# Fewer bf16 weight tiles written back in the first pass of a transformer block, the rest read as floats again and copied later

**Profile.** One profiled execution on the slowest core, in us unless ns is written; L12 is line 12 of the kernel. 1 busy time (PEld: TensorE's weight loads), 2 busy tenths in 40 slices (PEclk: granted clock), 3 DMA queues, 4 the chain that ended last, 5 costly groups with the idle time before them and its releaser, 6 DMA issues.

```text
span 5301.2 us, 90554 instructions; the slowest of 8 cores (5252.9 to 5301.2 us)
## 1 busy us (share of the span) xinstructions
PE 4902.8 (92%) x32147; PEld 2921.1 (55%) x32514; DVE 2063.3 (39%) x4611; ACT 1369.6 (26%) x3377; POOL 680.3 (13%) x1236
## 2 busy tenths in 40 slices
PE   5778899999998799999999999998999999999993
PEld 3333344455543344468886444447888644588841
DVE  2222222577766423234443333223444204664333
ACT  2221111543310011166442011139655301000000
POOL 1112233100000122300000032310000130000000
PEclk8999999999999899999999999999999999999996
DMA  9999987799899977743334586752333457685554
GB/s 183 194 195 163 159 195 208 186 215 211 210 211 225 244 225 213 209 111 109 107 107 132 165 270 197 216 159 84 97 97 97 116 153 230 202 262 166 152 145 142
DMA packets 394616, 922.84 MB, mean 174 GB/s; under 512 B 43203, under 2 KB 129348, under 8 KB 372676
## 3 DMA queue, kind: packets, MB, share of 16 engines
q0 software_dynamic: 123648, 411.12, 34.4%
q1 hardware_dynamic: 270532, 505.90, 32.5%
HBM read 828.77 MB, written 224.40 MB: 199 GB/s over the span
## 4 chain that ended last, share of the span: by engine, by line
PE 75%; DMA 15%; ACT 3%; DVE 2%; issue 2%; DVEq 1%; POOL 0%; SPq 0%; another core or an unknown queue 0%; ACTq 0%; POOLq 0%
PE pb L886 21%; PE pb L842 14%; PE pb L812 13%; PE pb L988 11%; PE pb L926 7%; PE pb L726 4%; DMA ring<-wq 3%; DMA big<-k 3%; DMA wqb<-ring 3%; PE pb L761 3%; DMA ring<-wob 2%; ACT tmp L1485 2%; DMA ring<-wo 1%; ACT big L1460 1%; DMA big<-x 1%
## 5 line engine op out<-in xcount | busy, mean ns | idle before, releaser
L886 PE MATMUL pb<-big,ring 128*128 128x256 bf16 x10752 | 1323.4, 273 | 14.7 <-ACT tmp L1566 2.9
L1485 ACT ACTIVATE tmp<-pb,eb_sb 128x64 bf16<-128x64 f32 (+4 forms) x2720 | 1004.7, 501 | 999.4 <-DVE pb L1218 549.0
L886 PEld LDWEIGHTS pb<-big,ring 128*128 128x128 fp8e4 x10752 | 1048.8, 98 | 196.4 <-issue 6.5
L812 PE MATMUL pb<-big,ring 128*128 128x512 bf16 x4224 | 943.6, 382 | 79.2 <-DMA ring<-wq 70.5
L842 PE MATMUL pb<-ring,big 128*128 128x512 bf16 x4008 | 906.5, 385 | 70.6 <-DMA ring<-wob 39.0
L812 PEld LDWEIGHTS pb<-big,ring 128*128 128x128 bf16 x4224 | 408.9, 98 | 566.2 <-issue 101.0
L842 PEld LDWEIGHTS pb<-ring,big 128*128 128x128 bf16 x4096 | 401.6, 99 | 570.7 <-issue 112.5
L988 PE MATMUL pb<-ring,big 128*128 128x512 fp8e4 x2688 | 597.3, 386 | 0.9 <-DVE tmp L1279 0.9
L726 PE MATMUL pb<-Vb,tmp 128*128 128x129 bf16 x4352 | 463.1, 220 | 36.3 <-ACT tmp L1485 23.0
L926 PE MATMUL pb<-big 128*128 128x512 bf16 x2021 | 480.7, 379 | 2.8
L603 POOL DMA_DIRECT2D ring<-wob x384 | 212.7, 560 | 1925.4 <-PE pb L988 766.3
(11 more groups left out here) (101 smaller groups left out, 2847.6 us busy)
## 6 DMA issues: line engine op xcount, KB each, us to landing
ring<-w SPq DMA_DIRECT2D x1008, 256.0 KB, 2.7
ring<-wqb POOLq DMA_DIRECT2D x408, 256.0 KB, 5.0
ring<-wob POOLq DMA_DIRECT2D x384, 256.0 KB, 5.4
w<-big SPq DMA_DIRECT2D x96, 640.0 KB, 9.0
xf<-x SPq DMA_DIRECT2D x50, 1024.0 KB, 10.3
big<-k POOLq DMA_DIRECT2D x96, 512.0 KB, 8.2
ring<-wq POOLq DMA_DIRECT2D x136, 256.0 KB, 13.9
wqb<-ring SPq DMA_DIRECT2D x136, 256.0 KB, 12.7
```

Source lines behind the costliest of these rows:

```text
L812: m = t.matmul(out, piece(n)[:, (c % 8) * 128:(c % 8 + 1) * 128], xn_moving(c), start=(c == 0), stop=(c == 31))
L886: m = t.matmul(half2(bk), piece8(n)[:, c * 128:(c + 1) * 128], op_moving(src, SLOT_OF[k], c), start=(c == 0 and k in (0, 1, 2, 6)), stop=( ...
L1485: m = s.activation(PT[:, g % 4, off:off + w], pb[S0 + g % 2][:, off:off + w], AF.Exp, bias=eb[:, col:col + 1], scale=SCALE)
```

**Old kernel.**

- time of two runs: 5287.77 and 5846.59 us
- profiled execution, its time: 5302.86 us
- its span, slowest core: 5301.2 us
- TensorE (PE) busy: 4902.8 us, 92%
- granted TensorE clock, mean of that core: 0.977
- software DMA queue: 411.12 MB, 34.4% of the 16 engines' span
- hardware DMA queues: 505.90 MB, 32.5%
- `("qkv", 0)`, the first pass: 68 to 443 us
- `("wo", 0)`: 443 to 702 us
- `("qkv", 1)`, the second pass: 702 to 960 us
- units recoded, first two layers and third layer: 966 to 1486 us and 1486 to 1749 us

**Task.**

```python
def attn(x, Wqkv, Wo):              # 32 query heads, one key/value head, d = 128
    qkv = x @ Wqkv                  # [B, 2048, 4096] @ [4096, 4096 + 256]
    scores = einsum('bqhd,bkd->bhqk', q, k) * d ** -0.5
    probs = softmax(where(causal, scores + alibi, -1e30))
    return einsum('bhqk,bkd->bqhd', probs, v).reshape(B, S, H) @ Wo

def conn_dense(k, x):               # k: boolean [4096, 4096]
    return x @ where(k, 1.0, -1.0)

def ei_dense(x, k, scale, p=0.8):   # the last 20% of the inputs times -4
    return scale * conn_dense(k, concat([x[..., :3277], -4.0 * x[..., 3277:]]))

def ffn(x, k0, s0, k1, s1, k2, s2):
    h = relu(s0 * conn_dense(k0, x)) * 2.0
    h = relu(ei_dense(h, k1, s1)) * 2.0
    return ei_dense(h, k2, s2)

x = x + layernorm(attn(layernorm(x), Wqkv, Wo))
x = x + layernorm(ffn(layernorm(x), k0, s0, k1, s1, k2, s2))
# x: [8, 2048, 4096] float32
```

**Modification.** Only the first 24 of the 34 tiles, in the order in which they are used, are written back in the first block. The other ten are read as floats from `wq` in the second block as well, and are copied from `wq` to `wqb` on the gpsimd queue, DRAM to DRAM, at units 4, 13, 22, ..., 85 of the 96. The third block's stage waits for these copies. `BACK`, the number of pieces whose write-back is waited for, falls from 136 to 96.

```diff
-BACK = BASE["wo", 0]
+BACK_TILES = 24
+BACK = 4 * BACK_TILES
...
+    sCpQ = sem("sCpQ")
...
                         if kind == "qkv":
-                            src = (wqb_h if i else wq_h)[QKV_ORDER[p]]
+                            plain = i == 0 or (i == 1 and p >= BACK_TILES)
+                            src = (wq_h if plain else wqb_h)[QKV_ORDER[p]]
...
                     if u % 3 == 2:
                         gp.dma_start(out=wob_h[u // 3], in_=wo_h[u // 3]
                                      ).then_inc(sCpO, 16)
+                    if u % 9 == 4 and u < 90:
+                        f = QKV_ORDER[BACK_TILES + u // 9]
+                        gp.dma_start(out=wqb_h[f], in_=wq_h[f]).then_inc(sCpQ, 16)
                 gp.wait_ge(sCpO, 16 * 32)
                 ring_load(("wo", 1))
+                gp.wait_ge(sCpQ, 16 * 10)
                 ring_load(("qkv", 2))
...
-                for p in range(34):
+                for p in range(BACK_TILES):
                     write_back(("qkv", 0), p)
                     if p == 5:
                         x_load(sy, (0, 1, 0))
```

**Predicted.** The prediction took the DMA engines, not TensorE, to set the pace where the change acts. Minus 22, plus 6, plus 2, plus 15 came to about 0 on 5288 to 5303 us, so it forecast 5293 us, range 5262 to 5328.

**After the run.** Slower: a run takes 0.99% more time than it did.

The change makes the kernel about 1% slower. It takes 5336.22 to 5349.64 us, against 5287.27 to 5293.96 us before. Some executions have the cores of one die at a lower granted clock and take longer; they are left out of every time given here, and in the experiments, where few executions had both dies at their usual clock, a time is that of the slowest core of a die at that clock, the median over such dies. The ratio is 1.0099, with a 95% interval of 1.0084 to 1.0114. The forecast, 5293 us with 5262 to 5328 as range, missed it on the slow side. The profiled execution took 5349.19 us; its slowest core, core 5, has a span of 5347.7 us.

The account below looks back on a forecast made before the run.

Parts of the forecast that it names:

- First pass: ten write-backs fewer save 22 us: End of the first query, key and value pass: ten tiles fall from 11.0 us to about 8.7, minus 22 us.
- Second pass: ten float tiles cost 6 us: Second pass, 7.6 us a tile: its last tiles become about as slow as the output projection's, plus 6 us.
- Seven copies in the first two recoded layers cost 2 us: Weight conversions, DMA share 0.89: seven copies of 5 to 7 us each against about 50 us free, plus 2 us.
- Three copies in the third layer cost 15 us: Third layer's weight conversions, DMA share 1.02: nothing is free, so three copies add 15 us.
- strongest way to the slow side: All ten copies delay conversion loads by 10 us or more, clock falls, second pass slows: 5410 us; slower by over 2%, 0.04.

Follow-up runs that it names:

- second profile: The changed kernel, unchanged, run again on another chip beside the kernel with copies in pairs: 5307.3 us against 5264.6 before there, ratio 1.0092.

**Why the prediction was wrong.**

**The main cause of the outcome is the ten copies.** They lengthened the stretch in which the feed-forward weights are recoded by 56 to 69 us (37 to 50 in its first two layers, 19 in the third), against 24 us gained in the first pass. With the copies left out, and the ten tiles read as floats in every block, the kernel took 19 us less than before, with the recoding at 545.7 and 263.0 us; with the copies alone added to the kernel before it took 80 us more.

The forecast was 5293 us with a range of 5262 to 5328 us, and no change of over 2%. The change did stay within 2%; the time lies above the range. Its steps, one by one:

**First pass: ten write-backs fewer save 22 us.** Right. The stage fell from 365.8 to 342.2 us, and TensorE's wait for float weights from 60 to 43 us (medians of the cores). The DMA share of the stage went from 1.03 to 0.99.

**Second pass: ten float tiles cost 6 us.** Wrong in size: 0 us, 248.2 us before and after. The share rose from 0.71 to 0.83 and had room; blocks 3 and 4 also kept their 248 us when they read the floats. The forecast measured a float tile by the first output projection, about 8 us a tile at a share of 0.90, and took that as this stage's coming pace. The loads only had to hold a pace of 7.3 us a tile, 248 us over 34; the 7.6 us that the forecast read came from a stretch that began 15 us before the stage.

**Seven copies in the first two recoded layers cost 2 us, since each takes 5 to 7 us of DMA time, 0.89 of that time is taken and about 50 us is free. This is the step that failed.** They cost 37 to 50 us. Two parts of it were wrong.

The first is the size of a copy. The forecast gave no rows for its 5 to 7 us. The DMA share times the length of these two layers is 483 us without copies and 538 to 572 us with the seven in their different forms, so 8 to 13 us a copy. That is an estimate from the profiles, and it includes what the transfers lose to each other when the engines are busy. Seven such copies take 56 to 89 us where about 62 us was free.

The second is that an average share was taken for room. The recoding works unit by unit with few buffers, three for the sums and four for the rest. On the core read a copy of 1 MB took 16.2 to 18.8 us from issue to landing, two units' time, and came one unit before a copy of the output projection's weights. A store with both in flight took 22 to 24 us to land at the median, in the two profiles of the changed kernel and in the one with the copies alone; with one in flight it took 10 to 11, and before 7. VectorE waited for such stores, 22 us in all at the median of the cores in one profile and 8 in the other, where before it had no such wait, and its waits for loads doubled from 40 to 82 us. It masks and scales for attention in the same order of work, so TensorE's waits for attention rose from 2.4 to 38.8 us in the first profile and to 29.1 us in the second. TensorE's granted clock in the stretch fell from 1.00 to 0.97 and it was busy 12.5 us longer for the same matmuls, a second price of the same gaps. The share was only 0.95, so time on the DMA engines was left over while the kernel waited.

The form of the copies accounts for about half of it. On the chip where the whole copies, alone, made these layers 39 us longer than in the kernel without copies, the same bytes in quarters of 32 rows made them 17 us longer, and whole copies spaced evenly among the others 21 us. In quarters the stretch was full, at a share of 1.01: 567 us of DMA work in 563 us. So their 17 us are what the added work costs by itself when nothing is left to fill. For the evenly spaced copies, at a share of 0.98, this is not shown, as they still touched each other. Copies issued in strict pairs gave 50 us without any wait of VectorE for a store, but with 62 us in long waits for loads instead of 18. So late stores are one way in which whole copies hurt and late loads another; no run separates their shares.

The Trainium skill, "DMA: Bandwidth & Descriptors", section "Queues, rings and completion order", states that each DMA engine takes turns between the queues that have work for it, a whole packet at a time. The stores are on another queue than the copies, and that they land later while copies are in flight is in line with it; no run here shows the turns themselves. The issues of stores that took 9 to 18 us, 92.7 us in all on one core where before there was one of 4.4 us, stand beside this, and why an issue is held no run here shows either. In the first two layers no wait of VectorE for a store, 53 of them over the eight cores, was for one issued behind such an issue.

**Three copies in the third layer cost 15 us, as nothing is free there.** Right in mechanism, a little low: 18.8 us in the first profile of the changed kernel and 19.1 in the second, about 6 us a copy. Against the kernel without copies, whose third layer took 263.0 us, it is 25 us. Quarters and even spacing left 24 and 28 us of it on that kernel's own chip, as is to be expected where the share is already 1.02. TensorE's wait for recoded weights there rose from 28 to 45 us.

**Sum.** Forecast: -22 + 6 + 2 + 15, about 0. Measured in the two profiles of the changed kernel: -24 + 0 + 50 + 19 = +45, and -25 + 0 + 37 + 19 = +31. In the first the output projections add 14 us, most of it a slow third one that did not return in the second profile, and the kernel became 50 us slower. The second falls some 12 us short of the 43 us measured on its chip; there is no profile of the kernel before on that chip, so where the rest lies is open. The forecast's strongest way to the slow side named the right place, copies holding up the recoding's loads and the clock falling in the gaps, but charged 10 us for each of the ten copies and the second pass as well, and was given 4 in 100. Between its 100 us and the forecast's own 17 us for the ten copies nothing was weighed, and the 56 to 69 us measured lie there.

**What to carry to other kernels.**

A DMA share of 0.9 in a stretch does not mean that a tenth can be given away: where a chain of small transfers with three or four buffers sets the pace, ask how long the added transfer is in flight against one step of the chain, here 17 against 8.5 us, and whether it overlaps another like it. Price the transfer by its work in a busy stretch, here 8 to 13 us of all engines for a copy that had been put at 5 to 7. If a bulk copy must go there, cutting it up or spacing it helped where there was some room (39 us became 17 and 21) and not where there was none; better, ask whether it is needed at all, since reading the floats each time cost nothing in a stage at a share of 0.71. Follow the engine that waits on the transfers to everything else that it does in order, for that is where TensorE will wait. And when a wait and a strange event stand side by side in a trace, look up which transfer ended the wait: here it had been issued before the event.

**What the runs showed of the hardware.**

- A store of 640 KB on the sync queue landed in 22 to 24 us at the median while two DRAM to DRAM copies with a cast, 1 MB written each, were in flight on the gpsimd queue, in 10 to 11 us beside one of them, and in 7 us in the kernel before. In strict pairs of copies it was 12.7 us, so the order of issue matters too.
- A DMA issue on the sync queue, 0.3 to 1 us as a rule, took up to 18 us beside such copies. In the three recoded layers of the changed kernel 151 issues on the eight cores took over 4 us, all but one with at least one copy in flight, and 121 ended within 4 us of a copy's landing. Two copies are not needed for it: before there were 35, 34 of them beside a single copy.
- The same work in smaller transfers used the engines better: a share of 1.01 and 214 GB/s, against 0.95 and 201.
- Ten of 34 tiles read as floats in place of bf16 cost nothing in any of the three later passes: 248 us each with 34 bf16 tiles and with 24.
